# Attention scores of the second query tile as three passes on high and low parts

## The edit

The scores of t=1 are formed by `split_product` from fp32r high and low parts of the 128 queries of the four heads and of the 256 keys. ScalarE writes the high parts (k_hi 128x256, q_hi 128x512) of item i+1 in the middle of item i, ahead of the first eviction of unit b. GpSimd subtracts them to get the low parts, ahead of the rotations of item i. The scores of t=0 stay as they were. Three small buffers of the expert choice move into a part of `probs`.

```diff
--- before.py
+++ after.py
@@ build: buffers
+        q_hi = sb("q_hi", [P, REP, P], F32R)
+        q_lo = sb("q_lo", [P, REP, P], F32R)
+        k_hi = sb("k_hi", [P, S], F32R)
+        k_lo = sb("k_lo", [P, S], F32R)
...
-        logits = sb("logits", [P, 2, E])
-        hot = sb("hot", [P, 2, 2, E])
-        gate = sb("gate", [P, 2, E])
...
+        spare = probs[:, 2 * D:2 * D + 8 * E]
+        hot = spare[:, 0:4 * E].rearrange("p (t k e) -> p t k e", t=2, k=2)
+        gate = spare[:, 4 * E:6 * E].rearrange("p (t e) -> p t e", t=2)
+        logits = spare[:, 6 * E:8 * E].rearrange("p (t e) -> p t e", t=2)
...
+        def second_queries(i):
+
+            j, s = divmod(i, 2)
+            return qT[:, j & 1, :, s * S + P:(s + 1) * S]
+
+        def item_keys(i):
+            j, s = divmod(i, 2)
+            return kT[:, j & 1, s * S:(s + 1) * S]
@@ TensorE, scores(i, t)
-                w = P * (t + 1)
-                for h in range(REP):
-                    at = W * t + h * w
-                    mm = pe.matmul(s_ps[:, at:at + w], qT[:, j & 1, h, s * S + t * P:s * S + (t + 1) * P],
-                                   kT[:, j & 1, s * S:s * S + w], start=True, stop=True, skip_group_check=True)
+                if t == 0:
+                    for h in range(REP):
+                        mm = pe.matmul(s_ps[:, h * P:(h + 1) * P], qT[:, j & 1, h, s * S:s * S + P],
+                                       kT[:, j & 1, s * S:s * S + P], start=True, stop=True, skip_group_check=True)
+                else:
+                    pe.wait_ge(ql_done, i + 1)
+                    pe.wait_ge(kl_done, i + 1)
+                    for h in range(REP):
+                        at = W + h * S
+                        mm = split_product(s_ps[:, at:at + S], (q_hi[:, h, :], q_lo[:, h, :]),
+                                           (k_hi[:, :], k_lo[:, :]), True, True)
@@ ScalarE
+            def scored_hi(i):
+
+                act.wait_ge(rope_done, ROPED * (i // 2 + 1))
+                if i:
+                    act.wait_ge(s_done[1], i)
+                split_hi(k_hi[:, :], item_keys(i), kh_done)
+                split_hi(q_hi[:, :, :], second_queries(i), qh_done)
...
                 normalise(i, 0, range(REP))
                 normalise(i, 1, range(0, 2))
+                if not last:
+                    scored_hi(i + 1)
                 if b is not None:
                     first_chunk(b)
                 normalise(i, 1, range(2, REP))
...
             ffn_position(0, PAIRS)
+            scored_hi(0)
             for n in FIRST[1:]:
                 first_chunk(n)
@@ GpSimd
+            def scored_lo(i):
+                pool.wait_ge(kh_done, i + 1)
+                pool.tensor_tensor(k_lo[:, :], item_keys(i), f32(k_hi[:, :]), ALU.subtract).then_inc(kl_done, 1)
+                pool.wait_ge(qh_done, i + 1)
+                pool.tensor_tensor(q_lo[:, :, :], second_queries(i), f32(q_hi[:, :, :]), ALU.subtract).then_inc(ql_done, 1)
...
                     rotate(r)
+            scored_lo(0)
             for r in roped(FIRST):
                 rotate(r)
...
+                if i + 1 < ITEMS:
+                    scored_lo(i + 1)
                 for r in roped(units_of(i)):
                     rotate(r)
```

More of the change, by code:

```diff
@@ L240, in build @@
         cosm_done, sinm_done, rope_done = sem("cosm_done"), sem("sinm_done"), sem("rope_done")
+        qh_done, ql_done, kh_done, kl_done = sem("qh_done"), sem("ql_done"), sem("kh_done"), sem("kl_done")
         vt_done, vh_done, vl_done = sem("vt_done"), sem("vh_done"), sem("vl_done")
```

## What the kernel has to compute

```python
x = x + 0.5 * ffn(layernorm(x))
# attention, on h = layernorm(x)
q = rope(h @ dequant(q_codes, q_scales)); k = rope(h @ dequant(k_codes, k_scales))
v = h @ dequant(v_codes, v_scales)
scores = einsum('bhqd,bhkd->bhqk', q, repeat(k, 4)) * 128 ** -0.5 + causal_mask
out = einsum('bhqk,bhkd->bhqd', softmax(scores), repeat(v, 4))
x = x + out @ dequant(o_codes, o_scales)
x = x + 0.5 * ffn(layernorm(x))
```

## Baseline

| | |
|---|---|
| median of three | 1364.67 us (1364.46 to 1365.25) |
| profiled execution, time | 1365.85 us |
| profiled execution, span | 1364.1 us, clock 0.995 |
| PE busy | 1321.8 us (97%) |
| PEld busy | 1115.0 us (82%) |
| DVE busy | 1118.3 us (82%) |
| ACT busy | 868.0 us (64%) |
| POOL busy | 662.6 us (49%) |
| chain that ended last | PE 90%, DVE 6%, ACT 3%, issue 1% |

### Profiler output for the unedited kernel

The page is one execution under the profiler, slowest core; times in us unless marked ns, Lnnn a source line. Parts: engine busy times, 40 slices in busy tenths (PEclk is TensorE's granted clock), DMA queues, the critical chain, the costliest instruction groups (busy, mean ns, idle before and its releaser), DMA issues.

```text
span 1364.1 us, 20594 instructions
## 1 busy us (share of the span) xinstructions
PE 1321.8 (97%) x6784; PEld 1115.0 (82%) x6784; DVE 1118.3 (82%) x2038; ACT 868.0 (64%) x2336; POOL 662.6 (49%) x524
## 2 busy tenths in 40 slices
PE   6989799999999999999999999999999999998998
PEld 5767578888888888888888888888888888887887
DVE  6767698888888888888888888888888888885664
ACT  4555566766676667666766676667666766766451
POOL 0013376555656565556565655565556565760000
PEclk9999899999999999999999999999999999999999
DMA  6011122312221222122222222222222222210011
GB/s 239 16 37 47 34 71 70 86 39 70 70 78 47 69 72 78 47 66 69 77 54 60 64 79 61 54 69 77 62 54 69 78 62 55 70 47 1 31 47 47
DMA packets 49578, 85.99 MB, mean 63 GB/s; under 512 B 7617, under 2 KB 8513, under 8 KB 49473
## 3 DMA queue, kind: packets, MB, share of 16 engines
q1 hardware_dynamic: 49472, 84.68, 22.8%
HBM read 38.52 MB, written 4.19 MB: 31 GB/s over the span
## 4 chain that ended last, share of the span: by engine, by line
PE 90%; DVE 6%; ACT 3%; issue 1%; DMA 0%; DVEq 0%; ACTq 0%
PE ps L393 15%; PE ps L395 15%; PE ps L394 15%; PE ps L504 12%; PE ps L530 12%; PE ps L505 12%; PE ps L546 4%; PE ps L539 2%; DVE bn L812 1%; PE ps L513 1%; PE ps L399 1%; DVE qT L960 1%; PE ps L448 1%; DVE x L920 1%; ACT probs L711 1%
## 5 line engine op out<-in xcount | busy, mean ns | idle before, releaser
L960 DVE SCALAR_TENSOR_TENSOR qT<-ps,qks,qT 128x512 f32<-128x512 f32 x384 | 287.3, 748 | 54.4 <-ACT qT L704 21.3
L504 PE MATMUL ps<-xT_hi,codes 128*128 128x512 f32 x768 | 308.7, 402 | 9.4 <-DVE vT L960 3.1
L505 PE MATMUL ps<-xT_lo,codes 128*128 128x512 f32 x768 | 301.1, 392 | 0.0
L711 ACT ACTIVATE probs<-ps,nmax 128x128 f32<-128x128 f32 (+1 forms) x512 | 208.9, 421 | 119.9 <-DVE nmax L987 119.9
L1106 POOL TENSOR_TENSOR qT<-qT,cosq 128x512 f32<-128x512 f32 x128 | 165.3, 1292 | 200.1 <-DMA swap<-qT 159.4
L393 PE MATMUL ps<-w_hi,oT_hi 128*128 128x512 f32 (+1 forms) x544 | 222.1, 408 | 2.8 <-DVE oT_lo L846 2.8
L395 PE MATMUL ps<-w_lo,oT_hi 128*128 128x512 f32 (+1 forms) x544 | 212.2, 390 | 0.0
L394 PE MATMUL ps<-w_hi,oT_lo 128*128 128x512 f32 (+1 forms) x544 | 212.0, 390 | 0.0
L1106 POOL TENSOR_TENSOR kT<-kT,cosk 128x512 f32<-128x512 f32 x32 | 40.9, 1278 | 333.4 <-DMA swap<-kT 247.4
L627 ACT ACTIVATE oT_hi<-ps 128x512 fp32r<-128x512 f32 (+1 forms) x144 | 86.2, 598 | 164.9 <-PE ps L395 127.2
L721 ACT ACTIVATE probs<-probs,rinv 128x128 f32<-128x128 f32 (+1 forms) x512 | 190.7, 460 | 0.0
(11 more groups left out here) (97 smaller groups left out, 2414.8 us busy)
## 6 DMA issues: line engine op xcount, KB each, us to landing
swap<-qT SPq DMA_DIRECT2D x256, 128.0 KB, 2.3
raw<-qkv_codes SPq DMA_DIRECT2D x48, 256.0 KB, 3.0
swap<-kT SPq DMA_DIRECT2D x64, 128.0 KB, 2.3
raw<-o_codes SPq DMA_DIRECT2D x32, 256.0 KB, 2.9
scl<-o_scales SPq DMA_DIRECT2D x32, 256.0 KB, 3.3
out<-x SPq DMA_DIRECT2D x8, 512.0 KB, 2.8
x<-x_in SPq DMA_DIRECT2D x1, 2560.0 KB, 13.1
qT<-f_weights SPq DMA_DIRECT2D x8, 256.0 KB, 5.9
```

Of the source, the lines that this page charges most:

```text
L504: pe.matmul(to, codes[:, u, c, :], xT_hi[:, duo, c, :], start=True, stop=False, skip_group_check=True)
L505: pe.matmul(to, codes[:, u, c, :], xT_lo[:, duo, c, :], start=False, stop=True, skip_group_check=True).then_inc(p_done, 1)
L711: mm = act.activation(probs[:, at:at + w], s_ps[:, at:at + w], ACT.Exp, bias=nmax[:, t, h:h + 1], accum_out=rsum[:, t, h:h + 1])
L960: dve.scalar_tensor_tensor(out=to, in0=bank_of((n, c)), scalar=scale_of(n, c), in1=to, op0=ALU.mult, op1=ALU.add).then_inc(ev_done, 1)
```

## Timing with the edit

Change in run time: -0.91%.

The kernel takes 1352.53 us in place of 1364.96 us (medians of four runs each), a ratio of 0.9909 with a 95% interval of 0.9893 to 0.9925: 12.4 us faster, where 18.7 us were forecast. The forecast's direction and range hold; a third of the gain is missing. This is the profile's page of the changed kernel: the span, the busy times, the granted clock in 40 slices, and the chain of work that ended last.

What follows compares the result with a forecast made beforehand. The prediction took TensorE to bound the 64 items: 1364.7 us less 20.5 us from the shorter scores plus 2 us for late evictions gave 1346 us, range 1341 to 1356 us.

Steps and rivals of the forecast that it cites:

- TensorE's own list bounds the kernel: 64 items: TensorE busy 97% of the span, 90% of the chain; shortening its list shortens the kernel if nobody comes late.
- 0.32 us an item: Second tile's scores on TensorE: twelve fp32r matmuls at 1.41 us replace eight float32 records at 1.73 us; 20.5 us over 64 items.
- ScalarE's splits, 0.9 to 1.0 us: Before unit b's first eviction: the splits fit ScalarE's idle 1.26 us (odd items, only just) and 1.72 us (even items).
- 2 us in the loop for late evictions in odd items: Unit b's eviction on ScalarE: delays of 0 to 0.15 us in each of 32 odd items, about 2 us.
- GpSimd should hide: GpSimd's low parts in each item: busy 49% of the span, results wanted only at the item's end, so no cost.
- the first item's splits may add up to 1 us: First item: its splits might cost up to 1 us, a term not included in the 1346 us sum.
- The way named for the other side: ScalarE waits for GpSimd's later rotations, unit b's eviction slips 0.8 us an item, about 1380 us; slower given 0.05.

Runs made afterwards that it cites:

- the passes alone: Against the change: only item 0 is split, all later items multiply item 0's high and low parts again; 1350.39 us, ratio 0.9877.
- the splits alone: Against the change: all splits made and waited for, but t=1 scores are plain float32 products of unsplit tensors; 1369.06 us, ratio 1.0024.
- item 0 plain: Against the change: second tile's scores of item 0 stay in plain float32, no splits before the loop; 1351.43 us, ratio 0.9893.
- its splits later: Against the change: ScalarE's two splits of item 0 moved behind the evictions of the next key and query unit; 1350.12 us, ratio 0.9884.
- two items plain: Against the change: second tile's scores of items 0 and 1 stay in plain float32, first splits are item 2's; 1350.79 us, ratio 0.989.

## Looking back

### Why the prediction was partly right

The main cause of the measured gain: TensorE sets the pace of the 64 items, and the three passes shorten its list. With the passes alone, and no splits in the loop, 59 items took 992.53 us in place of 1009.86 us, 0.294 us less each, or 18.8 us over 64 items by that rate. (0.6 us of it is no gain of the passes: one item of the kernel before was slow in its trace. Without that item they gain 0.283 us each.) Two prices of ScalarE's and GpSimd's splits into high and low parts, 2.0 us in the loop and 3.3 us at the start, bring it down to 13.5 us; the two profiled spans differ by 13.6 us, the medians by 12.4 us.

- The prediction said that TensorE's own list bounds the kernel and that what shortens it counts in full. Right: TensorE kept 90% of the chain of waits, and the loop became shorter by nearly what its list did.
- It put the gain at 0.32 us an item, 1.73 us for eight plain float32 records against 1.41 us for twelve fp32r matmuls, 20.5 us in all. Too high by 0.03 us an item, 1.7 us in all (0.04 us and 2.3 us without the slow item). The twelve take 1.52 us: the pace of 0.12 us was right, but the first one, behind plain float32, holds the second back to 0.21 us. A part of that returns, since the operation behind the scores no longer follows plain float32.
- It said that ScalarE's splits, 0.9 to 1.0 us, fit into the idle 1.26 and 1.72 us before the eviction of unit b. Right: 0.30 and 0.72 us of idle time are left there. With the splits made but the scores left in plain float32 the 59 items took 1009.90 us, as before (1009.86 us), and 0.6 us more if the slow item is left out.
- It allowed 2 us in the loop for late evictions in odd items. The size was right, 2.0 us (994.54 us with splits, 992.53 us without), but the way was another, so the hit is luck: in the item that was followed, not ScalarE's eviction came late but VectorE's dequantising of an output weight, which takes 1.15 us in place of 0.68 us when GpSimd makes its new low parts beside it. The 2.0 us lie in twelve odd items, all of which dequantise. So "GpSimd should hide" failed: its instructions hide, but what they do to VectorE does not.
- The term that failed most is "the first item's splits may add up to 1 us", which the sum of 1346 us left out. The start cost 3.3 us: from the last table load before the loop to the transposes of item 2 the changed kernel took 61.97 us against 59.52 us, and three items' scores in it had gained 0.9 us. Two delays do it, and each hides behind the other. The splits of item 0 stand before an eviction, and TensorE waits 2.74 us for it in place of 1.91 us. And GpSimd, which also makes the low parts of item 1, ends the rotations of the next job's queries about 3 us later than before, so that ScalarE can have to wait for them (1.70 us). With the first taken away alone the stretch took 61.0 us; with only item 0 split, so without the second, it took 61.75 us; with the first two items left plain, so without either, 59.65 us. These are single traces, and TensorE's clock has a part that they do not separate: the changed kernel, traced twice, reached item 1 after 44.9 us with 17.1 us at the 1.2 GHz level and after 43.1 us with 13.7 us at it.
- The way named for the other side was ScalarE waiting for GpSimd's rotations, 0.8 us an item, 1380 us. The wait exists, but only now and then. In item 1 GpSimd is behind with the first output weights. In the 59 items the two traces of the changed kernel have none. Where the DMA ahead of a rotation landed 2 us late, in item 61 of two other kernels, ScalarE waited 1.1 us, and with the splits alone it waited in five items, 0.4 to 0.6 us each.

In sum, from the forecast of 18.7 us: 1.7 us less gain from the passes and 3.3 us at the start are shown, 5.0 us of the 6.3 us that are missing by the medians. The remaining 1.3 us are no more than the spread between executions (medians 12.4 us apart, the profiled spans 13.6 us) and are left open. The total times of the kernels without the start's waits (1350.1 to 1351.4 us) agree with this but cannot prove it, as their intervals overlap with that of the change.

### What to carry to other kernels

Price a change that feeds the critical engine from helper engines twice: once for the steady loop and once for the start, where the helpers are behind and a new instruction stands in front of something that is waited for. Read the idle time of the helper at the very place where the new work is put; where it is larger than the work, the loop does not notice. When removing one wait at the start, look whether a second one ends just behind it; here 2 to 3 us of the loss stayed in the trace with either one alone removed, and 0.4 us with both. And where a total is compared with one trace of the kernel before, compare it item by item: one slow item there passed for a gain of 0.6 us.

### What the runs showed of the hardware

VectorE's dequantising (128x512, both inputs in SBUF, the on-chip memory) and GpSimd's subtractions and rotations hardly ran at the same time: wherever they met in these eight traces, the one that began first took its usual time, and the other ended as much later as if it had had to wait. (Where the two began within 0.02 us of each other, either came first.) Begun just behind a 128x256 subtraction, the dequantising took 1.15 us in place of 0.68 us, and the 128x512 subtraction behind it 1.74 us in place of 1.30 us. Begun just ahead of one, it kept its 0.68 us, and the 128x256 subtraction took 1.26 us in place of 0.74 us. VectorE's, then GpSimd's timeline of the changed kernel:

```profile
885.60 0.68 DVE L1003 SCALAR_TENSOR_TENSOR scl<-raw,scl 128x512 f32<-128x512 int32 x1
```

```profile
885.63 1.26 POOL L1159 TENSOR_TENSOR k_lo<-kT,k_hi 128x256 fp32r<-128x256 f32 x1
```

And in the kernel before, begun 0.01 us behind a 128x512 subtraction of 1.29 us, the dequantising took 1.83 us. The second one ended 0.55 us after the first where it was the dequantising, so a part of about 0.13 us still overlaps. VectorE's additions out of PSUM (128x512) keep 0.75 us in every kernel here, whether GpSimd runs or not. The Trainium skill says in "GPSIMD Engine Reference", section 1, that GpSimd shares its SBUF interfaces with VectorE and that instructions with two SBUF inputs contend. The trace agrees, with 0.47 us lost. The Trainium skill's page "SBUF — State Buffer", section Terms, adds that the loser blocks fully for the whole instruction of the other. The trace agrees, but for the 0.13 us.

Of TensorE's clock: from 150 to 181 us of the span, on nearly the same list of work, 6.8 us passed at the 1.2 GHz level in the trace of the kernel before. It was 17.1 and 13.7 us in the change's two traces, 17.1 us with the splits alone and 13.7 us with the three passes alone, which all had item 0's splits in front of the eviction. With that wait taken away it was 10.2 us (item 0 plain), 6.8 us (its splits later) and 10.2 us (two items plain). TensorE had sat idle for 3.1 us around or just before the beginning of the first of these stretches in all eight, and for 2.1 to 2.7 us before item 0's transposes; behind that second pause the level fell in five of the eight, once after 2.24 us of idle time, while once it stayed at 2.4 GHz after 2.37 us. So idle time stood at or just before each fall here, but the traces do not tie the length of a stretch to that of the pause.
